# Two decoder layers on eight Trainium2 cores: a gate product ahead of a wait, both norm moments first, a residual sum sooner, ring chunks in sixths

## The chip, the cores and the metric

The kernel runs on the 8 cores of one Trainium2 chip, as one launch. Each core works alone on one batch element's 512 tokens (two cores share an element and each writes half of its rows); there is no traffic between cores. The metric is the device time of the slowest core in microseconds. An execution is profiled as well, and its rows are from core 5, the slowest of that execution, unless another core is named.

## The reference

x has shape (4, 512, 256). Two layers, each an attention and a mixture of experts, each behind a layer norm without weights and added to x:

```
x = x + L0_attn(layernorm(x))     # gated linear attention, 8 heads, chunks of 128; o normalised by head, silu gate, Wo
x = x + L0_ffn(layernorm(x))      # 8 experts of 256, "golden" routing weights from sigmoid(x @ Wr / temperature)
x = x + L1_attn(layernorm(x))     # rms norm, 16 heads with rotary positions, causal softmax, Wo, and its own residual
x = x + L1_ffn(layernorm(x))      # 16 experts of 176, 2 of 4 groups, 4 experts; and a shared expert of 352

layernorm: (x - mean) / sqrt(var + 1e-5)
experts:   h = silu(x @ W_gate) * (x @ W_up);  out = sum over experts of weight_e * (h @ W_down)
```

## The kernel before

The program is written engine by engine: five instruction streams (PE, DVE, ScalarE, POOL, SyncE), each in an order written out by hand, joined by semaphores. An engine does its stream strictly in the order of the program. Every fp32 product is made of three products of rounded operands, high and low parts (`mm3`, L71 to L73), so each operand is rounded once (the high part, mostly on ScalarE) and subtracted once (the low part, on DVE or POOL).

**First attention** (`linear_attention`). Its 512 tokens are 4 tiles of 128, taken in two halves, f = 0 and 1. At its end ScalarE takes the root of the variance by half, DVE makes y (`scaled`, L424), ScalarE rounds it (`high`, L317), DVE makes the low part (`rest`, L428), PE multiplies with Wo (`projected`), and DVE adds the product to x (`added`, L455). `added(0)` is the last step of this stage on DVE, `added(1)` is called from inside the next stage.

**Experts** (`experts`) is one function for both layers: first with four tiles (HT = 2 tiles in a half, n = 512 tokens, chunks run ahead: 4), then with two (HT = 1, n = 256, ahead 8). Each half f has its layer norm: `moments` (L693, L697, L700), ScalarE's root (L650, L652), `normalised` (three small operations from L705, then xhat, L709). PE transposes xhat (`transposed`, L817), ScalarE rounds that (xT_hi, L655), DVE takes the low part (xT_lo, L714), PE multiplies with the router (`routed`, L823). Between these steps PE runs keep-clock matmuls whose results nobody reads: two (L80) behind each of the waits for "stats", "var_eps" and "rstd0" of a half, all in front of that half's `transposed`. Then come DVE's long chain of routing weights (it ends with wx, L750) and beside it PE's gate and up products of the first chunks. wx is transposed on PE (L855), copied by ScalarE (wT, L676), and `spread` (L800) gives each chunk's weights to all partitions; spread m waits for the scaling of an earlier chunk. `gated` (L732) multiplies silu(gate) with up, L763 scales by the weights, L756 takes the low part of h, `down` multiplies with W_down. PE takes up(c + ahead) and down(c - 1) in turn.

**The weights' ring.** SyncE loads one 128x768 chunk a time (`WeightStream.load`), ScalarE rounds it (`high`, L158), POOL subtracts (`low`, L164), whole or in pieces. POOL's stream: its part of the first attention, the first router, five chunks in thirds (SOON = 5), the sixth chunk once both xhat halves are done, chunks 6 and 7 once the routing weights are done, then layer 1's weights and the rest.

**SyncE** waits for both residual sums of the first attention (x_out at 2) before it issues layer 1's loads and the further chunks.

Of the kernel before, what the change touches and what calls it, by code (L numbers as in the profile page):

```python
# [123 lines left out]
class WeightStream:  # L124
# [22 lines left out]
    def of(self, c):  # L147
        return self.slots[self.slot[c]]
# [26 lines left out]
def linear_attention(nc, ctx, kept, x, psum, con, s, dram, weights, stream):  # L175
# [9 lines left out]
    HT = T // 2  # L185
# [140 lines left out]
    def vector(dve):  # L326
# [94 lines left out]
        def scaled(f):  # L421
            dve.wait_ge(s["gated"], f + 1)
            dve.wait_ge(s["o_rstd"], f + 1)
            dve.tensor_tensor(y[:, :, of(f)], sg[:, :, of(f)], rs[:, :, of(f)], ALU.mult).then_inc(s["y"], 1)  # L424

        def rest(f):
            dve.wait_ge(s["y_hi"], f + 1)
            dve.tensor_tensor(y_lo[:, :, of(f)], y[:, :, of(f)], y_hi[:, :, of(f)].bitcast(f32), ALU.subtract).then_inc(s["y_lo"], 1)  # L428
# [16 lines left out]
        gated(1)  # L445
        rest(0)
        scaled(1)
        rest(1)
        added(dve, 0)

    def added(dve, f):

        xf = x[:, CH * f:CH * (f + 1), :].rearrange("p i d -> p (i d)")
        dve.wait_ge(s["wo_psum"], f + 1)
        dve.tensor_tensor(xf, xf, bank(f), ALU.add).then_inc(s["x_out"], 1)  # L455

    def tensor(pe):
# [131 lines left out]
        projected(1)  # L589

    return {"sync": sync, "gpsimd": gpsimd, "scalar": scalar, "vector": vector, "tensor": tensor, "added": added}


def experts(nc, ctx, kept, tag, x, tiles, psum, con, conb, stream, first_chunk, chunks, small, n_exp, route_weights, early, rounded, ahead):
# [3 lines left out]
    HT = tiles // 2  # L598
# [44 lines left out]
    turned = lambda f: bank(2 + f)[:, 0:KC * HT * P].rearrange("p (k t) -> p k t", k=KC)  # L643

    spare = (conb[:, M_ID:M_ID + P], conb[:, M_Q:M_Q + T])

    def scalar(act):
        for f in range(2):
# [38 lines left out]
    def vector(dve, x_ready, add_second):  # L687
        step = Chain(dve, s["chain"])

        def moments(f):  # L690
            dve.wait_ge(x_ready, f + 1)
            for i in range(f * HT, (f + 1) * HT):
                last = dve.bn_stats(st[:, i, :], x[:, i, :])  # L693
            last.then_inc(s["stats"], 1)
            dve.wait_ge(s["stats"], f + 1)
            for i in range(f * HT, (f + 1) * HT):
                last = dve.bn_aggr(mv[:, i, :], st[:, i, :])  # L697
            last.then_inc(s["moments"], 1)
            dve.wait_ge(s["moments"], f + 1)
            dve.tensor_scalar(ve[:, tiles_of(f)], mv[:, tiles_of(f), 1], EPS, None, ALU.add).then_inc(s["var_eps"], 1)  # L700

        def normalised(f):
            of_half = tiles_of(f)
            dve.wait_ge(s["rstd0"], f + 1)
            step(dve.scalar_tensor_tensor(n1[:, of_half], r0[:, of_half], -0.5, r0[:, of_half], ALU.mult, ALU.mult))  # L705
            step(dve.tensor_tensor(n2[:, of_half], n1[:, of_half], ve[:, of_half], ALU.mult))
            step(dve.scalar_tensor_tensor(rstd[:, of_half], n2[:, of_half], 1.5, r0[:, of_half], ALU.add, ALU.mult))
            for i in range(f * HT, (f + 1) * HT):
                last = dve.tensor_scalar(xhat[:, i, :], x[:, i, :], mv[:, i, 0:1], rstd[:, i:i + 1], ALU.subtract, ALU.mult)  # L709
            last.then_inc(s["xhat"], 1)  # L710

        def rest(f):
            dve.wait_ge(s["xT_hi"], f + 1)
            dve.tensor_tensor(xT_lo[:, :, of(f)], turned(f), xT_hi[:, :, of(f)].bitcast(f32), ALU.subtract).then_inc(s["xT_lo"], 1)  # L714

        moments(0)
        add_second(dve, 1)
        normalised(0)
        moments(1)
        normalised(1)  # L720
        rest(0)
        rest(1)
        step(dve.memset(wx[:, :, 3 * n_exp:], 0.0))
        if n_exp == E1:
            step(dve.memset(wx[:, :, 3 * E1:3 * E1 + 1], 1.0))

        def gated(c):
            dve.wait_ge(s["up_psum"], c + 1)
            dve.wait_ge(s["silu"], c + 1)
            if c >= NG:  # L730
                dve.wait_ge(s["scaled"], c - NG + 1)
            dve.tensor_tensor(gat[c % NG][:, :], up_at(c), sil[c % DEEP][:, :], ALU.mult).then_inc(s["gated"], 1)  # L732

        beside = iter(range(ahead - 1))

        def meanwhile():

            for c in beside:
                return gated(c)

        dve.wait_ge(small_in, small_dmas)
        w = routing["vector"](dve, step, logits, side, meanwhile)

        parts = [wx[:, :, k * n_exp:(k + 1) * n_exp] for k in range(3)]
        left = (routing["rest0"], routing["rest1"])
        step(dve.tensor_copy(parts[0], w))
        step(dve.tensor_tensor(left[0][:, :, :], w, parts[0], ALU.subtract))
        step(dve.tensor_copy(parts[1], left[0][:, :, :]))
        step(dve.tensor_tensor(left[1][:, :, :], left[0][:, :, :], parts[1], ALU.subtract))
        dve.tensor_copy(parts[2], left[1][:, :, :]).then_inc(s["wx"], 1)  # L750
        for c in beside:
            gated(c)

        def low(c):
            dve.wait_ge(s["h_hi"], c + 1)
            dve.tensor_tensor(h_lo[c % HB][:, :], h[c % HB][:, :], h_hi[c % HB][:, :].bitcast(f32), ALU.subtract).then_inc(s["h_lo"], 1)  # L756

        for c in range(chunks):
            dve.wait_ge(s["gated"], c + 1)
            dve.wait_ge(s["spread_psum"], spread_of[c] + 1)  # L760
            if c >= HB:
                dve.wait_ge(s["h_lo"], c - HB + 1)
            dve.tensor_tensor(h[c % HB][:, :], bank(6 + spread_of[c] % 2)[:, 0:n], gat[c % NG][:, :], ALU.mult).then_inc(s["scaled"], 1)  # L763
            if c >= 1:
                low(c - 1)
            if c + ahead - 1 < chunks:
                gated(c + ahead - 1)
        low(chunks - 1)
# [8 lines left out]
    def tensor(pe):  # L777
        def product(c, name, tt=slice(0, n), done=True):

            slot = stream.of(first_chunk + c)  # L780
            pe.wait_ge(stream.s["low"], first_chunk + c + 1)
            out, at, used = (gate_at(c), 0, "silu") if name == "gate_psum" else (up_at(c), KC * P, "gated")
            if c >= DEEP:
                pe.wait_ge(s[used if n == T else "gated"], c - DEEP + 1)
            for k in range(KC):
                cc = slice(at + k * P, at + (k + 1) * P)
                last = mm3(pe, out[:, tt], slot.hi[:, cc], slot.lo[:, cc], xT_hi[:, k, tt], xT_lo[:, k, tt], k == 0, k == KC - 1)
            if done:
                last.then_inc(s[name], 1)

        def up(c, tt=slice(0, n), done=True):
            product(c, "gate_psum", tt, done)
            product(c, "up_psum", tt, done)
# [37 lines left out]
                last = pe.matmul(logits[:, i * n_exp:(i + 1) * n_exp], lgT[:, i * P:(i + 1) * P], fold, start=(i == 0), stop=True, skip_group_check=True)  # L831
            last.then_inc(s["logits"], 1)

        by_half = HT > 1
        pe.wait_ge(small_in, small_dmas)
        for f in range(2):
            for step in ("stats", "var_eps", "rstd0"):
# [12 lines left out]
        product(0, "up_psum")  # L850
        for c in range(1, ahead):
            up(c)
        pe.wait_ge(s["wx"], 1)
        for i in range(tiles):
            last = pe.transpose(bank(7)[0:WR, :].bitcast(bf16)[:, i * P:(i + 1) * P], wx[:, i, :], conb[:, M_ID:M_ID + P])  # L855
        last.then_inc(s["wT_psum"], 1)
        product(ahead, "gate_psum")
        pe.wait_ge(s["wT"], 1)
        spread(0)
        spread(1)  # L860
        product(ahead, "up_psum")
        for c in range(chunks):
            if c + 2 < chunks:
                spread(c + 2)
# [737 lines left out]
def build(nc, dram, out):  # L1602
    outer = ExitStack()
    with outer:
# [8 lines left out]
        stream = WeightStream(nc, outer, lasting, dram)  # L1613
# [40 lines left out]
        with nc.Block() as block:  # L1654
# [21 lines left out]
            @block.gpsimd  # L1676
            def _(pool):
                attention0["gpsimd"](pool)
                experts0["gpsimd"](pool)
                for c in range(SOON):  # L1680
                    stream.low(pool, c, 3)
                pool.wait_ge(experts0["xhat"], 2)
                stream.low(pool, SOON)
                pool.wait_ge(experts0["routed"], 1)
                for c in range(SOON + 1, RING):
                    stream.low(pool, c)
                split_rotary_weights(pool)
                for c in range(RING, CH0):
                    stream.low(pool, c)
                pool.wait_ge(stream.s["used"], 1)  # L1690
                for sem in first:
                    last = pool.sem_clear(sem)
                last.then_inc(cleared, 1)
                pad_rotary(pool)
                for c in range(CH0, CH0 + NEXT):
                    stream.low(pool, c, 6)
                pool.wait_ge(stream.s["used"], CH0)
                attention1["gpsimd"](pool)
                experts1["gpsimd"](pool)
                stream.low(pool, CH0 + RING, 6)  # L1700
                pool.wait_ge(experts1["routed"], 1)
                for c in range(CH0 + RING + 1, CH0 + CH1):
                    stream.low(pool, c)
# [156 lines left out]
```

## Time and profile before

| | |
|---|---|
| median of 3 runs (lowest to highest) | 256.55 us (256.22 to 257.5) |
| the profiled execution, its own time | 256.54 us |
| its span, slowest core (core 5); all cores | 254.2 us; 251.9 to 254.2 us |
| PE busy | 234.5 us, 92% of the span |
| DVE, ScalarE, POOL busy | 180.7, 127.2 and 123.6 us |
| mean granted TensorE clock, by core | 0.990 to 0.999 |

The page gives busy time by engine, and the chain that ended last: followed back from the last instruction, at each step to what released it. The timeline lists an engine's instructions by start and duration, and in brackets how long the engine was idle before one and what ended that wait. Independent operations of one engine overlap at their edges by up to 0.1 us, so pitches are taken from start to start. The granted clock is a share of 2.4 GHz: 0.50 is the lower level, 1.2 GHz.

### The profile page before, as it was taken

The numbers are of one execution on the slowest core, as the hardware profiler recorded it, in microseconds if no ns is written. First come the engines' busy times: TensorE is split into PE (matmuls) and PEld (weight loads), VectorE is DVE, ScalarE is ACT, GpSimd is POOL, SyncE is SP. The second block draws the span as 40 slices with busy tenths as digits, with TensorE's granted clock in tenths as the row PEclk, the third lists the DMA queues.
The fourth block names the chain that finished last, engine by engine and source line by source line (L and its number), as shares of the span: only waits on it lengthen the run. The fifth ranks groups of instructions, "written<-read, shape, count | busy, mean of one in ns | idle before, by whom it ended". The sixth has DMA issues, their size and how long they took to land.

```text
span 254.2 us, 4692 instructions; the slowest of 8 cores (251.9 to 254.2 us)
## 1 busy us (share of the span) xinstructions
PE 234.5 (92%) x1686; PEld 186.5 (73%) x1686; DVE 180.7 (71%) x443; ACT 127.2 (50%) x251; POOL 123.6 (49%) x137
## 2 busy tenths in 40 slices
PE   7598998799999999999899999989979989999994
PEld 2577865487787888889378545655738979999993
DVE  2879777667895758555868787882576989965472
ACT  2479963252435344437151357857425466666341
POOL 7318860202998444449600368205514079998200
PEclk9799999999999999999999999999999999999999
DMA  6999400970033241427600000000049405660001
GB/s 143 285 319 295 159 3 0 274 233 3 0 86 102 63 124 64 125 62 170 204 0 0 3 0 1 4 0 4 0 140 259 160 1 143 177 163 19 3 0 41
DMA packets 10166, 24.35 MB, mean 96 GB/s; under 512 B 1824, under 2 KB 3360, under 8 KB 10016
## 3 DMA queue, kind: packets, MB, share of 16 engines
q1 hardware_dynamic: 10144, 24.07, 32.5%
q8 instruction: 13, 0.21, 0.3%
q14 instruction: 9, 0.07, 0.1%
HBM read 23.80 MB, written 0.26 MB: 95 GB/s over the span
## 4 chain that ended last, share of the span: by engine, by line
PE 62%; DVE 20%; POOL 7%; ACT 5%; issue 3%; DMA 2%; SPq 0%; DVEq 0%; ACTq 0%
PE psum L71 14%; PE psum L72 13%; PE psum L73 13%; PE psum L80 3%; PE psum L1423 3%; POOL ring_lo L164 2%; PE psum L1461 2%; PE psum L1447 2%; DMA x<-in_x 2%; DVE psum L1272 2%; PE psum L527 2%; PE psum L800 2%; POOL l_w_lo L117 2%; DVE x_gat L732 1%; PE psum L1450 1%
## 5 line engine op out<-in xcount | busy, mean ns | idle before, releaser
L164 POOL TENSOR_TENSOR ring_lo<-ring_raw,ring_hi 128x128 fp32r<-128x128 f32 (+2 forms) x96 | 88.0, 950 | 59.7 <-ACT ring_hi L158 26.5
L71 PE MATMUL psum<-x_xT_hi,ring_hi 128*128 128x256 f32 (+1 forms) x166 | 56.8, 342 | 0.4 <-POOL ring_lo L164 0.4
L72 PE MATMUL psum<-x_xT_lo,ring_hi 128*128 128x256 f32 (+1 forms) x166 | 53.5, 323 | 0.0
L73 PE MATMUL psum<-x_xT_hi,ring_lo 128*128 128x256 f32 (+1 forms) x166 | 53.5, 322 | 0.0
L756 DVE TENSOR_TENSOR x_h_lo<-x_h,x_h_hi 128x256 fp32r<-128x256 f32 (+1 forms) x41 | 42.1, 1027 | 1.6 <-ACT x_h_hi L681 1.6
L663 ACT ACTIVATE x_sil<-psum 128x256 f32<-128x256 f32 (+1 forms) x41 | 18.9, 466 | 44.6 <-PE psum L73 44.5
L732 DVE TENSOR_TENSOR x_gat<-psum,x_sil 128x256 f32<-128x256 f32 (+1 forms) x41 | 21.5, 525 | 24.0 <-PE psum L73 23.3
L158 ACT ACTIVATE ring_hi<-ring_raw 128x768 fp32r<-128x768 f32 x41 | 33.6, 838 | 5.0 <-DMA ring_raw<-in_f 5.0
L71 PEld LDWEIGHTS psum<-x_xT_hi,ring_hi 128*128 128x128 f32 x166 | 31.5, 190 | 3.2 <-POOL ring_lo L164 0.7
L73 PEld LDWEIGHTS psum<-x_xT_hi,ring_lo 128*128 128x128 f32 x166 | 31.2, 188 | 2.8
L72 PEld LDWEIGHTS psum<-x_xT_lo,ring_hi 128*128 128x128 f32 x166 | 31.4, 189 | 2.3
L71 PE MATMUL psum<-ring_hi,x_h_hi 128*128 128x256 f32 x114 | 32.7, 287 | 0.0
L72 PE MATMUL psum<-ring_lo,x_h_hi 128*128 128x256 f32 x114 | 31.9, 279 | 0.0
L73 PE MATMUL psum<-ring_hi,x_h_lo 128*128 128x256 f32 x114 | 31.7, 278 | 0.0
L681 ACT ACTIVATE x_h_hi<-x_h 128x256 fp32r<-128x256 f32 (+1 forms) x41 | 20.3, 496 | 8.1 <-DVE x_h L763 4.7
L763 DVE TENSOR_TENSOR x_h<-psum,x_gat 128x256 f32<-128x256 f32 (+1 forms) x41 | 21.3, 519 | 3.2 <-PE psum L800 3.0
L80 PE MATMUL psum<-conb 128*128 128x512 bf16 (+1 forms) x85 | 21.6, 380 | 1.0 <-DVE x L775 0.8
L71 PEld LDWEIGHTS psum<-ring_hi,x_h_hi 128*128 128x128 f32 x114 | 21.5, 189 | 0.7 <-DVE x_h_lo L756 0.2
L72 PEld LDWEIGHTS psum<-ring_lo,x_h_hi 128*128 128x128 f32 x114 | 21.5, 188 | 0.5
L73 PEld LDWEIGHTS psum<-ring_hi,x_h_lo 128*128 128x128 f32 x114 | 21.4, 188 | 0.0
L1272 DVE CUSTOM_DVE_ANT_0 psum<-psum,conb 128x512 f32<-128x512 f32 (+1 forms) x32 | 17.3, 579 | 2.4 <-PE psum L1423 2.3
L1142 ACT ACTIVATE a_prob<-psum 128x512 f32<-128x512 f32 x24 | 14.2, 597 | 8.0 <-PE psum L1450 7.9
(307 smaller groups left out, 413.7 us busy)
## 6 DMA issues: line engine op xcount, KB each, us to landing
ring_raw<-in_f SPq DMA_DIRECT2D x41, 384.0 KB, 4.7
l_rope<-in_rope SPq DMA_DIRECT2D x1, 1092.5 KB, 10.7
e_sel<-in_sel SPq DMA_DIRECT2D x1, 800.0 KB, 12.8
l_w_raw<-in_w SPq DMA_DIRECT2D x1, 768.0 KB, 5.5
con<-in_con SPq DMA_DIRECT2D x1, 528.5 KB, 7.7
x<-in_x SPq DMA_DIRECT2D x2, 256.0 KB, 4.2
a_w_raw<-in_w SPq DMA_DIRECT2D x1, 512.0 KB, 7.5
e_sel<-in_sel SPq DMA_DIRECT2D x1, 512.0 KB, 8.4
```

Source lines behind the costliest of these rows:

```text
L71: pe.matmul(out, w_hi, x_hi, start=first, stop=False, skip_group_check=True)
L72: pe.matmul(out, w_hi, x_lo, start=False, stop=False, skip_group_check=True)
L73: return pe.matmul(out, w_lo, x_hi, start=False, stop=last, skip_group_check=True)
L80: pe.matmul(unread, left, right, start=True, stop=True, skip_group_check=True)
L158: act.activation(self.of(c).hi[:, :], self.of(c).raw[:, :], ACT.Copy).then_inc(self.s["high"], 1)
L164: last = pool.tensor_tensor(self.of(c).lo[:, part], self.of(c).raw[:, part], self.of(c).hi[:, part].bitcast(f32), ALU.subtract)
L663: act.activation(sil[c % DEEP][:, :], gate_at(c), ACT.Silu).then_inc(s["silu"], 1)
L681: act.activation(h_hi[c % HB][:, :], h[c % HB][:, :], ACT.Copy).then_inc(s["h_hi"], 1)
L732: dve.tensor_tensor(gat[c % NG][:, :], up_at(c), sil[c % DEEP][:, :], ALU.mult).then_inc(s["gated"], 1)
L756: dve.tensor_tensor(h_lo[c % HB][:, :], h[c % HB][:, :], h_hi[c % HB][:, :].bitcast(f32), ALU.subtract).then_inc(s["h_lo"], 1)
L763: dve.tensor_tensor(h[c % HB][:, :], bank(6 + spread_of[c] % 2)[:, 0:n], gat[c % NG][:, :], ALU.mult).then_inc(s["scaled"], 1)
L1272: last = dve.tensor_tensor_reduce(score, score, later, 1.0, -BIG, ALU.add, ALU.max, mx[:, slot, h:h + 1])
```

## The change

Five edits. (1) DVE calls `added(dve, 0)` ahead of `rest(1)` instead of behind it. (2) In the experts with more than one tile in a half, DVE does moments of both halves first and normalises then; the second experts (one tile in a half) keep the old order. (3) In the second experts, PE does the gate product of chunk `ahead` in front of the wait for the routing weights' wx, and its up product between their transpose and the wait for wT, where the gate product stood; the first experts keep the old order. (4) `by_half` is defined earlier, for the use in both. (5) POOL takes the first five ring chunks in six pieces each instead of three.

```diff
@@ linear_attention, vector @@
         gated(1)
         rest(0)
         scaled(1)
+        added(dve, 0)
         rest(1)
-        added(dve, 0)
@@ experts @@
     spare = (conb[:, M_ID:M_ID + P], conb[:, M_Q:M_Q + T])
+    by_half = HT > 1
@@ experts, vector @@
         moments(0)
         add_second(dve, 1)
-        normalised(0)
-        moments(1)
+        if by_half:
+            moments(1)
+            normalised(0)
+        else:
+            normalised(0)
+            moments(1)
         normalised(1)
         rest(0)
         rest(1)
@@ experts, tensor @@
-        by_half = HT > 1
         pe.wait_ge(small_in, small_dmas)
...
         for c in range(1, ahead):
             up(c)
+        if not by_half:
+            product(ahead, "gate_psum")
         pe.wait_ge(s["wx"], 1)
         for i in range(tiles):
             last = pe.transpose(bank(7)[0:WR, :].bitcast(bf16)[:, i * P:(i + 1) * P], wx[:, i, :], conb[:, M_ID:M_ID + P])
         last.then_inc(s["wT_psum"], 1)
-        product(ahead, "gate_psum")
+        product(ahead, "gate_psum" if by_half else "up_psum")
         pe.wait_ge(s["wT"], 1)
         spread(0)
         spread(1)
-        product(ahead, "up_psum")
+        if by_half:
+            product(ahead, "up_psum")
@@ build, gpsimd @@
                 for c in range(SOON):
-                    stream.low(pool, c, 3)
+                    stream.low(pool, c, 6)
                 pool.wait_ge(experts0["xhat"], 2)
```

## Rows read from the trace of the kernel before

**Rows 1.** The page: the chain that ended last, by engine.
```profile
PE 62%; DVE 20%; POOL 7%; ACT 5%; issue 3%; DMA 2%; SPq 0%; DVEq 0%; ACTq 0%
```

**Rows 2.** Timeline of DVE, 39 to 50 us: start, us, operation [idle before, releaser].
```profile
40.55 0.69 DVE L428 TENSOR_TENSOR a_y_lo<-a_y,a_y_hi 128x512 fp32r<-128x512 f32 x1 [0.70 <-ACT a_y_hi L317]
41.16 0.68 DVE L455 TENSOR_TENSOR x<-x,psum 128x512 f32<-128x512 f32 x1
41.87 0.75 DVE L693 BATCH_NORM_STATS2 x_st<-x 128x6 f32<-128x256 f32 x2
...
43.02 0.68 DVE L455 TENSOR_TENSOR x<-x,psum 128x512 f32<-128x512 f32 x1
...
44.21 0.73 DVE L709 TENSOR_SCALAR x_xhat<-x,x_mv,x_rstd 128x256 f32<-128x256 f32 x2
44.86 0.74 DVE L693 BATCH_NORM_STATS2 x_st<-x 128x6 f32<-128x256 f32 x2
...
46.59 0.16 DVE L705 SCALAR_TENSOR_TENSOR x_n<-x_r 128x2 f32<-128x2 f32 x1 [0.51 <-ACT x_r L652]
...
47.18 0.73 DVE L709 TENSOR_SCALAR x_xhat<-x,x_mv,x_rstd 128x256 f32<-128x256 f32 x2
```

**Rows 3.** Timeline of PE, the same stretch (x6: six matmuls merged).
```profile
39.75 0.63 PE L80 MATMUL psum<-a_w_hi 128*128 128x512 f32 x2
...
42.82 1.47 PE L80 MATMUL psum<-conb 128*128 128x512 bf16 x6
45.00 0.66 PE L817 MATMUL psum<-con,x_xhat 128*128 128x128 f32 x4 [0.71 <-DVE x_xhat L709]
45.66 1.56 PE L80 MATMUL psum<-conb 128*128 128x512 bf16 x6
47.98 0.66 PE L817 MATMUL psum<-con,x_xhat 128*128 128x128 f32 x4 [0.75 <-DVE x_xhat L709]
```

**Rows 4.** Timeline of PE, first attention's first transposes: cores 3, 2, 6, 7, 5.
```profile
7.67 0.65 PE L467 MATMUL psum<-con,a_xhat 128*128 128x128 f32 x4 [1.31 <-DMA con<-in_con]
...
8.53 1.39 PE L467 MATMUL psum<-con,a_xhat 128*128 128x128 f32 x8 [1.42 <-DMA con<-in_con]
...
8.69 0.66 PE L467 MATMUL psum<-con,a_xhat 128*128 128x128 f32 x4 [1.54 <-DMA con<-in_con]
...
8.73 1.97 PE L467 MATMUL psum<-con,a_xhat 128*128 128x128 f32 x8 [2.67 <-DMA con<-in_con]
...
8.72 0.84 PE L467 MATMUL psum<-con,a_xhat 128*128 128x128 f32 x4 [2.25 <-DVE a_xhat L350]
```

**Rows 5.** The list of cores: span and mean granted clock.
```profile
core 2: 253.1 us, clock 0.999
core 3: 251.9 us, clock 0.999
...
core 5: 254.2 us, clock 0.993
```

**Rows 6.** Stretches of core 5: length, busy by engine, granted clock, DMA share, GB/s.
```profile
9.00:12.00 3.00, 2.69 (x14) 2.29 (x12) 2.48 (x7) 1.58 (x3) 1.70 (x3) 0.50 1.01 324
12.00:15.00 3.00, 2.68 (x18) 2.38 (x17) 2.00 (x7) 0.90 (x3) 1.51 (x2) 0.93 0.86 265
```

**Rows 7.** Timeline of PE, 203.5 to 207.2 us, second experts.
```profile
204.66 0.29 PE L855 MATMUL psum<-conb,x_wx 128*128 128x128 bf16 x2 [0.78 <-DVE x_wx L750]
...
205.55 0.39 PE L800 MATMUL psum<-x_wT,e_sel 128*128 128x256 bf16 x2
...
207.08 0.28 PE L800 MATMUL psum<-x_wT,e_sel 128*128 128x256 bf16 x1 [0.31 <-DVE x_h L763]
```

**Rows 8.** Timeline of POOL's ring pieces, and of DVE at 37 and 115 us.
```profile
29.27 6.62 POOL L164 TENSOR_TENSOR ring_lo<-ring_raw,ring_hi 128x256 fp32r<-128x256 f32 x9 [1.25 <-ACT ring_hi L158]
...
113.10 11.85 POOL L164 TENSOR_TENSOR ring_lo<-ring_raw,ring_hi 128x128 fp32r<-128x128 f32 x24 [0.67 <-ACT ring_hi L158]
...
37.49 0.69 DVE L428 TENSOR_TENSOR a_y_lo<-a_y,a_y_hi 128x512 fp32r<-128x512 f32 x1
...
115.06 0.77 DVE L756 TENSOR_TENSOR x_h_lo<-x_h,x_h_hi 128x512 fp32r<-128x512 f32 x1
```

## The prediction, made before the changed kernel ran

> **What bounds the kernel now.** I read the page's chain by engine first, then the chain's stretches in time. TensorE (PE) holds 62% of the chain and VectorE (DVE) 20% [rows 1]; GpSimd (POOL), which carries part of this change, holds 7%. So an edit pays only where PE stands idle for DVE. The change touches four places, and I looked at each in the timeline of the engine that waits there.
>
> The first is the seam between the first attention and the first experts, from 39.9 to 50 us. DVE is in the chain through all of it: it waits 0.70 us for y_hi, does rest(1) (L428), then added(0) (L455), both halves' statistics, and waits 0.51 us for ScalarE's root before the second half's normalisation, which starts at 47.18 [rows 2]. PE follows: its transposes of the second half start at 47.98, after 0.75 us of waiting, and everything behind them in the first experts is PE's own dense work or hangs on the routing [rows 3]. The second place is the start of the second experts (204.7 to 207.1), the third POOL's first five ring chunks (23.8 to 35.9).
>
> **1. added(0) ahead of rest(1).** added(0) needs the first half's product. PE starts its keep-clock matmuls behind that product at 39.75; at the other half they start at 42.82 and DVE's sum at 43.02 [rows 2, 3], 0.20 later, so added(0) could start at 39.75 + 0.20 = 39.95. It starts the next DVE operation 0.61 later (as rest(1) to added(0): 41.16 - 40.55), so rest(1) can start at 40.56 against 40.55 now: the sum fits into the 0.70 us of waiting. moments(0) starts 0.6 us sooner. But added(1) waits for PE's second product, and that starts when rest(1) is done, as before. The 0.20 us between 42.82 and 43.02 says that added(1) already starts when PE lets it. It stays at 43.03. So the 0.6 us are won in front of added(1) and waited away there: added(1) is what is late next. Cost or gain on the path: 0.0; if the sum started 0.1 late, all of that would be added.
>
> **2. Both moments first, four-tile case.** From added(1) at 43.03 the order becomes moments(1), normalised(0), normalised(1). Start-to-start pitches of now: sum to statistics 41.87 - 41.16 = 0.71 (the start 41.87 is that of the first statistics after the sum; 44.86 is the same operation for the second half); moments(1) lasts 44.86 to 46.08, where DVE's 0.51 us of waiting begins (46.59 - 0.51), thus 1.22; newton to xhat 47.18 - 46.59 = 0.59; xhat to the next operation 44.86 - 44.21 = 0.65 [rows 2]. So moments(1) starts at 43.74 and ends at 44.96; normalised(0) can start about 0.08 before that, its root having been ready for long: newton at 44.88, xhat(0) at 45.47, done 46.20; newton(1) at 46.12, xhat(1) at 46.71, done 47.44. The second half's xhat comes 47.91 - 47.44 = 0.47 us sooner, since ScalarE's root hides beside normalised(0). The first half's comes 46.20 - 44.94 = 1.26 us later.
>
> That first half is what PE is fed with. PE's program is fixed: six keep-clock matmuls, transposed(0), two keep-clock matmuls behind each of the waits for stats(1), var_eps(1) and rstd0(1), transposed(1). Now the second six lie between the two transposes in time that DVE needs anyway, in [rows 3] from 45.66 on. Afterwards transposed(0) starts at 46.20 + 0.06 = 46.26 (the 0.06 is 45.00 against 44.94 now) and takes 0.66, to 46.92; all three waits are met by then, and the six run back to back: from the first six, five pitches and one 0.38 us duration make 1.47, so a pitch is 0.22 and six take 1.31. They end at 48.23. **transposed(1) starts at 48.23 instead of 47.98: 0.25 us later, though its data came 0.47 us sooner.** Bounds: if PE starts the keep-clock matmuls 0.52 instead of 0.66 behind the transposes, it is 0.1; nothing makes it more than 0.3. I take 0.25. xT_hi(1), xT_lo(1), the router's product and the routing weights all move with it, and so do POOL's chunks behind the routing wait and the whole PE-bound remainder. xT_lo(0), 0.1 us behind xhat(1), stays ahead of PE. SyncE waits for the second sum alone, which stays at 43.7, so the layer-1 loads start as now.
>
> **3. The clock.** PE is idle from 44.29 (42.82 + 1.47) to 46.26, thus 1.97 us, where it is idle 0.71 us now [rows 3]. This kernel has one other place with the same shape: keep-clock matmuls, an idle stretch, the transposes of the first attention. Its idle time differs from core to core. Cores 3 and 2 had 1.31 and 1.42 us and kept the clock; cores 6 and 7 had 1.54 and 2.67 us, the shortest and longest of the six that lost it, and core 5 had 2.25 [rows 4]. In the list of cores those two show a mean granted clock of 0.999, core 5 0.993 [rows 5]. On core 5 the clock was at its lower level, 1.2 GHz (0.50), through 9 to 12 us, and 0.93 on the mean of the next three, so it was low for some 3.4 us (3.0 + 0.07 x 3 / 0.5) [rows 6]. A stretch of 1.97 us lies among the ones that lost it. I expect the clock to fall at the seam on some of the cores in nearly every execution, and the slowest core counts. While it is low, PE's work takes twice as long. What stands there for PE is the six keep-clock matmuls (1.31, becoming 2.6) and transposes (0.66; core 5's first at 8.72 took 0.84 with the fall on its way, so I estimate 1.1 for all of it at the lower level), and then the router and gate products, which are done just before xT_lo(1) comes. A fall ahead of the keep-clock matmuls costs 1.3 + about 0.3; one in their middle 0.7 + 0.45 and some 0.4 on the products. More than 3.4 / 2 = 1.7 can't be lost in one such stretch. With part 2's 0.25 that is 1.3 (a late fall) to 1.9. I take **+1.7 in all**. Bounds of the term: 0 (it holds on every core) to 1.7 on top of the 0.25.
>
> **4. The gate product ahead of the routing weights' wait (two-tile case).** PE is idle 0.78 us before the weights' transpose at 204.66, and a 128x256 product is six matmuls of about 0.12, 0.70 us: it fits. But the up product then stands where the gate product stood, between that transpose and the spreads, so these stay at 205.55; and the fourth spread, behind which PE's next product is queued, starts at 207.08 because DVE's second scaling ends then, with PE idle 0.31 us before it [rows 7]. The chain transposes, wT, spread, scaling, gating, scaling is untouched. PE's idle time moves from one side of it to the other: 0.78 + 0.31 becomes 0.08 + 1.01. **Worth 0.0**; at best 0.1.
>
> **5. Sixths.** Fifteen 128x256 instructions become thirty of 128x128. Nine thirds took 6.62 us, 0.74 each; sixths later in this kernel take 0.49 (24 in 11.85) [rows 8]. Three chunks then take 18 x 0.49 = 8.9 instead of 6.6 us, and POOL ends at 38.2 instead of 35.9 if it starts at 29.3. PE wants the first of them only behind its transposes at 47.98 [rows 3]: almost 10 us of cover. What DVE wins beside shorter pieces it gives back waiting for ScalarE, as in the 0.70 us before rest(1) [rows 2]. It newly meets POOL at rest(0) (37.49, 0.69 us) [rows 8]. Sixths beside the same kind of operation cost it 0.08 (0.77 against 0.69), and that delays the first product, added(0) and rest(1) by as much, since part 1 used up the slack. 0 to 0.08; I take 0.
>
> The port rule of the Trainium skill (SBUF — State Buffer, Who interferes with whom) prices this higher: a DVE operation with two SBUF inputs and a GpSimd one that reads SBUF hold one port pair in turn, for a whole instruction. The row with 0.77 speaks against a whole wait there. By that rule rest(0) could wait for one piece.
>
> **The rivals.** (a) **The clock holds on the late cores.** For it: 1.97 us is not far over 1.42, and dense work follows sooner than at the start. Then only 0.25 is left: 256.54 + 0.25 = **256.8**. (b) **The other side: the 0.78 us before the weights' transpose is really filled.** If the fourth spread were not late for DVE, the 0.70 of the product would be saved, and if PE began the six matmuls early enough, the 0.47 as well: 256.54 - 0.70 = **255.8**, with both 255.4. It decides at scaling(1) ending before 206.4 instead of 207.0; the 0.31 us of idle in front of the fourth spread speaks against it, on every core. (c) **POOL's pieces hold rest(0).** A whole piece of 0.49 in front of rest(0) passes through added(0) and rest(1): 256.54 + 0.25 + 0.49 = **257.3** without the clock. This is the port rule of the Trainium skill's page SBUF — State Buffer, named above. (d) **The change doesn't do what it says**: the branch could miss its case. The diff's four-tile test is the one that now guards the half products, so this has no chance of note.
>
> **How the numbers follow.** The profiled execution took 256.54 (span 254.2, 2.3 around it), the median of the runs is 256.55: no correction. Clock falls: 256.54 + 1.7 = **258.2** (own range 257.8 to 258.7), chance 0.60. (a) 0.25, (c) 0.05, (b) 0.10. The range 256.4 to 258.8 takes in the first three. Half a per cent, 1.3 us, is about what a measurement of this kernel can tell from no change. Slower by more than that (over 257.8) is nearly all of the first case: 0.58. Faster by more needs (b) with more than it has: 0.03. The rest, 0.39, is within.
>
> **What would show it.** Part 1: DVE's L455 at about 39.95, L428 still at 40.56. Part 2: the second xhat near 46.7, PE's six keep-clock matmuls in one block directly in front of transposes that start at 48.2 or later. Part 3: a granted clock of 0.50 somewhere in 46 to 51 on several cores, mean clocks near 0.985, and cores that keep it about 1.5 us ahead. Part 4: the fourth spread still 2.4 us behind the weights' transpose. Part 5: POOL busy to 37 or 38. I am wrong if PE's transposes of the second half start before 47.9, or if the clock stays at 1.00 there on all cores.

## The result, and the profile after

The changed kernel takes **258.0 us** (median of 9 runs) where the kernel before, run beside it, takes 256.36 (9 runs): the medians are 1.64 us apart. The ratio is 1.0053, 95% interval 1.0037 to 1.0069, or about 1.4 us: a small loss, clear of noise. The profiled execution took 257.8 with a span of 255.6. The forecast was 258.2. In some executions of any of these kernels (one of the nine here, 283.31 us, and most of those of E1 to E8) some cores run the later part at a granted clock of 0.81; the ratios leave them out, and for E1 to E3 and E5 to E8 only the stages and cores ahead of that are read, no totals.

The page's chain by engine [rows 1], and the granted clock in 40 slices of core 0, the slowest:

```profile
PE 65%; DVE 19%; POOL 7%; ACT 4%; issue 3%; DMA 2%; SPq 0%; DVEq 0%; ACTq 0%
...
PEclk9799999799999999999999999999999999999999
```

PE has more of the chain, and there are two dips of the clock: the one of the start, which cores of the kernel before show too, and a second in the eighth slice (45 to 51 us). The list of cores [rows 5] falls into two groups:

```profile
core 0: 255.6 us, clock 0.987
...
core 5: 252.8 us, clock 0.999
...
core 7: 255.0 us, clock 0.986
```

Cores 0, 1, 2 and 7 stand at 0.986 or 0.987 with spans of 255.0 to 255.6, the others at 0.998 to 1.000 with 252.3 to 253.9. The eight executions behind the ratio agree: 32 of their 64 cores have a mean clock of 0.984 to 0.987, and in each of the eight the slowest core is one of these (before, in 29 executions: 7 of 232 cores). I read the seam on one core of each group. DVE's timeline on core 5, then on core 0 (the last three rows) [rows 2]:

```profile
38.29 0.69 DVE L424 TENSOR_TENSOR a_y<-a_sg,a_rs 128x512 f32<-128x512 f32 x1 [0.81 <-ACT a_rs L313]
39.23 0.69 DVE L455 TENSOR_TENSOR x<-x,psum 128x512 f32<-128x512 f32 x1 [0.26 <-PE psum L73]
39.84 0.68 DVE L428 TENSOR_TENSOR a_y_lo<-a_y,a_y_hi 128x512 fp32r<-128x512 f32 x1
...
42.30 0.69 DVE L455 TENSOR_TENSOR x<-x,psum 128x512 f32<-128x512 f32 x1 [0.62 <-PE psum L73]
...
44.74 0.73 DVE L710 TENSOR_SCALAR x_xhat<-x,x_mv,x_rstd 128x256 f32<-128x256 f32 x2
...
45.97 0.74 DVE L710 TENSOR_SCALAR x_xhat<-x,x_mv,x_rstd 128x256 f32<-128x256 f32 x2
...
36.28 0.86 DVE L424 TENSOR_TENSOR a_y<-a_sg,a_rs 128x512 f32<-128x512 f32 x1 [2.04 <-ACT a_rs L313]
...
39.34 0.69 DVE L424 TENSOR_TENSOR a_y<-a_sg,a_rs 128x512 f32<-128x512 f32 x1 [0.81 <-ACT a_rs L313]
...
43.36 0.69 DVE L455 TENSOR_TENSOR x<-x,psum 128x512 f32<-128x512 f32 x1 [0.62 <-PE psum L73]
```

The order is the one foreseen: added(0) fits into the wait in front of rest(1), and added(1) now waits 0.62 us for PE; the two xhats come 2.44 and 3.67 us behind it (forecast 2.44 and 3.68). PE's timeline, core 5 first, then core 0 from 46.60 on [rows 3]:

```profile
42.10 1.47 PE L80 MATMUL psum<-conb 128*128 128x512 bf16 x6
45.53 0.66 PE L822 MATMUL psum<-con,x_xhat 128*128 128x128 f32 x4 [1.96 <-DVE x_xhat L710]
46.02 1.46 PE L80 MATMUL psum<-conb 128*128 128x512 bf16 x6
47.32 0.60 PE L822 MATMUL psum<-con,x_xhat 128*128 128x128 f32 x4
...
49.33 0.29 PE L828 MATMUL psum<-x_xT_hi,e_router 128*16 128x256 f32 x1 [0.24 <-DVE x_xT_lo L715]
...
46.60 0.66 PE L822 MATMUL psum<-con,x_xhat 128*128 128x128 f32 x4 [1.97 <-DVE x_xhat L710]
47.09 2.40 PE L80 MATMUL psum<-conb 128*128 128x512 bf16 x6
49.29 1.06 PE L822 MATMUL psum<-con,x_xhat 128*128 128x128 f32 x4
51.77 0.29 PE L828 MATMUL psum<-x_xT_hi,e_router 128*16 128x256 f32 x1
```

Both cores idle 1.96 or 1.97 us in front of transposed(0). On core 5 the six keep-clock matmuls take 1.46; on core 0 they take 2.40. The stretches of core 0 (length, busy by engine, granted clock, DMA share, GB/s) [rows 6] show why: 2.4 GHz before and after, 1.2 GHz between.

```profile
46.00:47.00 1.00, 0.40 (x4) 0.40 (x5) 0.93 (x5) 0.00 (x0) 0.00 (x0) 1.00 0.39 92
48.00:49.00 1.00, 1.00 (x4) 0.44 (x3) 0.62 (x1) 0.00 (x0) 1.00 (x1) 0.50 1.21 244
51.00:52.00 1.00, 1.00 (x9) 0.83 (x9) 0.95 (x3) 0.00 (x0) 0.00 (x0) 1.00 1.12 254
```

Below I measure **the seam** from added(1), DVE's second L455, to PE's router product of the second half, on each core. Before, it is 7.02 or 7.03 us on all eight. After, it is 7.03 to 7.05 on the four cores that kept the clock and 8.41, 8.27, 8.27 and 8.68 on cores 0, 1, 2 and 7. In front of it, from scaled(1) (the second L424) to added(1), it is 3.85 to 3.87 us before and 4.01 to 4.05 after; core 5 of before and core 0 of after have 3.86 and 4.02. The two ends before, on core 5 (added(1) at 43.02 [rows 2]):

```profile
39.16 0.69 DVE L424 TENSOR_TENSOR a_y<-a_sg,a_rs 128x512 f32<-128x512 f32 x1 [0.98 <-ACT a_rs L313]
...
50.05 0.29 PE L823 MATMUL psum<-x_xT_hi,e_router 128*16 128x256 f32 x1
```

POOL's pieces on core 0 [rows 8], and PE at the second experts on core 5 [rows 7], where the last write of wx starts at 203.74:

```profile
29.46 8.42 POOL L164 TENSOR_TENSOR ring_lo<-ring_raw,ring_hi 128x128 fp32r<-128x128 f32 x18 [0.40 <-ACT ring_hi L158]
```

```profile
203.97 0.29 PE L861 MATMUL psum<-conb,x_wx 128*128 128x128 bf16 x2
...
204.86 0.39 PE L805 MATMUL psum<-x_wT,e_sel 128*128 128x256 bf16 x2
205.73 0.28 PE L805 MATMUL psum<-x_wT,e_sel 128*128 128x256 bf16 x1 [0.48 <-DVE x_h L768]
206.39 0.28 PE L805 MATMUL psum<-x_wT,e_sel 128*128 128x256 bf16 x1 [0.38 <-DVE x_h L768]
```

The 0.78 us of idle time before the weights' transpose is gone. In its place stand 0.48 and 0.38 us before the third and fourth spread, and the fourth still starts 2.65 us behind wx (before: 207.08 against 204.43, also 2.65).

### The profile page after: what moved, and what is told of

Read it like the earlier page. It is cut to its first block, busy times and chain, and to the rows that moved or that the text cites. A ratio compares the mean times of both kernels' runs of the same rounds, so it can differ in the third digit from the quotient of the medians.

```text
span 255.6 us, 4699 instructions; the slowest of 8 cores (252.3 to 255.6 us)
## 1 busy us (share of the span) xinstructions
PE 235.5 (92%) x1678; PEld 188.0 (74%) x1686; DVE 182.2 (71%) x443; ACT 127.7 (50%) x251; POOL 126.3 (49%) x152
## 4 chain that ended last, share of the span: by engine, by line
PE 65%; DVE 19%; POOL 7%; ACT 4%; issue 3%; DMA 2%; SPq 0%; DVEq 0%; ACTq 0%
PE psum L71 15%; PE psum L72 14%; PE psum L73 14%; PE psum L80 4%; PE psum L1430 3%; POOL ring_lo L164 2%; PE psum L1468 2%; PE psum L1454 2%; DVE psum L1279 2%; DMA x<-in_x 2%; PE psum L527 2%; POOL l_w_lo L117 2%; PE psum L805 1%; DVE x_gat L737 1%; PE psum L1457 1%
## 5 line engine op out<-in xcount | busy, mean ns | idle before, releaser
L164 POOL TENSOR_TENSOR ring_lo<-ring_raw,ring_hi 128x128 fp32r<-128x128 f32 (+1 forms) x111 | 90.6, 851 | 58.7 <-ACT ring_hi L158 25.7
L761 DVE TENSOR_TENSOR x_h_lo<-x_h,x_h_hi 128x256 fp32r<-128x256 f32 (+1 forms) x41 | 44.0, 1074 | 1.8 <-ACT x_h_hi L682 1.8
L80 PE MATMUL psum<-conb 128*128 128x512 bf16 x81 | 21.5, 393 | 1.4 <-DVE x L780 1.0
```

The costliest lines, as they stand in the source:

```text
L80: pe.matmul(unread, left, right, start=True, stop=True, skip_group_check=True)
L164: last = pool.tensor_tensor(self.of(c).lo[:, part], self.of(c).raw[:, part], self.of(c).hi[:, part].bitcast(f32), ALU.subtract)
```

## The experiments

E9 to E12 are set against 256.43 us for the kernel before (29 runs).

**E1, the order of the moments alone.** On the kernel before:

```
+    by_half = HT > 1
...
-        normalised(0)
-        moments(1)
+        if by_half:
+            moments(1)
+            normalised(0)
+        else:
+            normalised(0)
+            moments(1)
         normalised(1)
```

> Only the first experts' order moments(1) before normalised(0) is taken over; the sum, the gate product and the thirds stay as before. Theory (PE is idle 1.97 us in front of the first half's transposes, and the granted clock falls to 1.2 GHz there on some cores): 257.8 us, +1.4 on before; from the second residual sum to the second half's router product 7.03 us on cores that keep the clock, 8.3 to 8.7 on those that lose it. Rival (the loss comes from the other edits, the sum or the sixths): 256.4 us and a clock of 1.00 from 42 to 52 us on all cores.

The seam is 7.04 or 7.05 us on cores 0, 3 and 6 and 8.25 to 8.72 on the other five. With the clock held it is at most 0.03 longer than before. scaled(1) to added(1) is 3.86, as before.

**E2, all but the moments.** The changed kernel, with the edit of E1 undone:

```
-        if by_half:
-            moments(1)
-            normalised(0)
-        else:
-            normalised(0)
-            moments(1)
+        normalised(0)
+        moments(1)
```

> The changed kernel with the first experts' order put back. Theory: 256.5 us, +0.16 on before from the later second residual sum (4.02 instead of 3.86 us behind the last y), clock 1.00 in the seam on all cores, and nothing from the gate product. Rival (the other edits carry the loss): 257.8 us. Rival of the gate product (its 0.70 us is saved): 255.8 us.

PE's timeline of E2, core 3 (added(1) at 42.75):

```profile
49.77 0.29 PE L824 MATMUL psum<-x_xT_hi,e_router 128*16 128x256 f32 x1
```

The seam is 7.01 to 7.03 on all eight cores, with the clock at 2.4 GHz there. E1 has the order of the moments alone and falls, E2 has all the rest and doesn't: the fall comes with that order. But 4.00 to 4.03 us in front of it stays: that 0.16 belongs to one of the other parts. (The ratio of E2, 1.0044 with an interval of 0.9891 to 1.0197, is too wide to say anything.)

**E3 and E5, keep the clock in the gap.** The changed kernel; PE does both halves' keep-clock matmuls before transposed(0). E5 repeats E3.

```
             for step in ("stats", "var_eps", "rstd0"):
                 pe.wait_ge(s[step], f + 1)
                 keep_clock(pe, bank(5), *spare)
-            transposed(f)
+            if not by_half:
+                transposed(f)
+        if by_half:
+            transposed(0)
+            transposed(1)
```

> The changed kernel, but PE does the second half's six keep-clock matmuls in front of the first half's transposes, where the new order leaves it idle. Theory: the longest idle time at the seam is under 1 us, the clock holds on all cores, and the second half's transposes start as soon as its xhat is done, 4.5 us behind the second residual sum instead of 5.0: 256.36 + 0.16 - 0.49 = 256.0 us. Rival (the clock falls for another reason, such as DVE's or the transfers' activity): 0.50 between 45 and 51 us on some cores still, 257.2 us or more.

> The kernel of e3 once more, on another chip, for its time: in e3 the cores showed 6.58 us from the second residual sum to the second half's router product, on all eight. Theory: 256.36 + 0.16 - 0.45 = 256.1 us, thus 1.9 us less than the changed kernel. Rival (what is won at the seam is given back later, at POOL's chunks): 256.5 us.

PE's timeline of E5, core 5 (added(1) at 43.00), and below it the stretch that was PE's gap:

```profile
44.54 1.56 PE L80 MATMUL psum<-conb 128*128 128x512 bf16 x6 [0.26 <-DVE x_st L694]
46.24 0.65 PE L822 MATMUL psum<-con,x_xhat 128*128 128x128 f32 x4
47.48 0.66 PE L822 MATMUL psum<-con,x_xhat 128*128 128x128 f32 x4 [0.58 <-DVE x_xhat L710]
...
49.58 0.28 PE L828 MATMUL psum<-x_xT_hi,e_router 128*16 128x256 f32 x1
```

```profile
45.00:48.00 3.00, 2.28 (x13) 1.06 (x12) 2.64 (x11) 1.00 (x3) 0.50 (x1) 1.00 0.56 197
```

No idle time is over 0.58 us, the clock stays at 2.4 GHz, and the seam is 6.56 to 6.58 on all eight cores in both runs: 0.45 shorter than before. The second xhat comes 0.48 us sooner (3.68 instead of 4.16 behind added(1)), and now PE can use it: its own order had hidden the gain. Neither run has a time to compare.

**E4, the gap without the new order.** The kernel before, with the three waits and the keep-clock matmuls of the second half left out (only work that nobody reads):

```
         for f in range(2):
-            for step in ("stats", "var_eps", "rstd0"):
-                pe.wait_ge(s[step], f + 1)
-                keep_clock(pe, bank(5), *spare)
+            if f == 0 or not by_half:
+                for step in ("stats", "var_eps", "rstd0"):
+                    pe.wait_ge(s[step], f + 1)
+                    keep_clock(pe, bank(5), *spare)
             transposed(f)
```

> The kernel before, without the second half's six keep-clock matmuls in the first experts; nothing else is changed, DVE's order is the old one. PE then does the first transposes and is idle for 2.3 us. Theory (idle PE, not the new order, costs the clock): 0.50 behind 46 us on some cores, and 257.3 to 257.8 us. Rival (the loss is made by the new order's back-to-back matmuls): 256.4 us and a clock of 1.00.

PE's timeline of E4, core 1:

```profile
44.23 0.66 PE L817 MATMUL psum<-con,x_xhat 128*128 128x128 f32 x4 [0.71 <-DVE x_xhat L709]
47.20 1.12 PE L817 MATMUL psum<-con,x_xhat 128*128 128x128 f32 x4 [2.32 <-DVE x_xhat L709]
```

Here the order of the moments is that of before, and PE is idle 0.71 and 2.32 us with four transposes between. Six of eight cores lost the clock, and from added(1) to the first wx they take 19.51 to 19.88 us where the other two take 18.60 and 18.61 (before: 18.60 to 18.62). So idle time on PE makes the fall, not what DVE does meanwhile. Its time stays open: the two of its four runs that enter a ratio gave 256.55 and 258.23 us, and the expected 257.3 to 257.8 is neither shown nor excluded.

**E6, where the 0.16 us comes from.** E5 with thirds again:

```
                 for c in range(SOON):
-                    stream.low(pool, c, 6)
+                    stream.low(pool, c, 3)
```

> The kernel of e5 with GpSimd's first five ring chunks in thirds again. Theory (the sixths run on until 38 us, hold DVE's y of the first half by 0.17 us, and the early sum passes that on): y in 0.69 us, the second residual sum 3.86 us behind the last y, and 255.9 us. Rival (the 0.16 us is the early sum's own): 4.02 us still, 256.1 us.

DVE's timeline of E6, core 3:

```profile
35.31 0.69 DVE L424 TENSOR_TENSOR a_y<-a_sg,a_rs 128x512 f32<-128x512 f32 x1 [1.67 <-ACT a_rs L313]
...
38.36 0.69 DVE L424 TENSOR_TENSOR a_y<-a_sg,a_rs 128x512 f32<-128x512 f32 x1 [0.97 <-ACT a_rs L313]
...
42.21 0.69 DVE L455 TENSOR_TENSOR x<-x,psum 128x512 f32<-128x512 f32 x1 [0.61 <-PE psum L73]
```

scaled(0) is back at 0.69 us, and scaled(1) to added(1) takes 3.84 or 3.85 on all cores. The sixths are needed for the 0.16; E10 asks whether they are enough.

**E7, the gate product alone.** The kernel before, with that edit alone:

```
         for c in range(1, ahead):
             up(c)
+        if not by_half:
+            product(ahead, "gate_psum")
         pe.wait_ge(s["wx"], 1)
...
-        product(ahead, "gate_psum")
+        product(ahead, "gate_psum" if by_half else "up_psum")
         pe.wait_ge(s["wT"], 1)
         spread(0)
         spread(1)
-        product(ahead, "up_psum")
+        if by_half:
+            product(ahead, "up_psum")
```

> The kernel before with the gate product ahead of the routing weights' wait in the second experts, and nothing else. Theory: the same time as before, 256.4 us, and 2.65 us from wx to the fourth spread as before; PE's idle time only changes its place. Rival (0.70 us of PE's work is hidden): 255.7 us.

PE's timeline of E7, core 3, where the last write of wx starts at 204.31:

```profile
206.30 0.28 PE L801 MATMUL psum<-x_wT,e_sel 128*128 128x256 bf16 x1 [0.48 <-DVE x_h L764]
206.97 0.28 PE L801 MATMUL psum<-x_wT,e_sel 128*128 128x256 bf16 x1 [0.38 <-DVE x_h L764]
```

On cores 2 to 7, which have the full clock there, the fourth spread starts 2.65 or 2.66 us behind wx, behind waits of 0.48 and 0.38, as in the changed kernel. The edit shortens nothing at this place, alone as little as with the others.

**E8, free the spreads.** E6, with the up product behind the first two spreads, so that nothing but the weights' own chain is ahead of them:

```
-        product(ahead, "gate_psum" if by_half else "up_psum")
+        if by_half:
+            product(ahead, "gate_psum")
         pe.wait_ge(s["wT"], 1)
         spread(0)
         spread(1)
-        if by_half:
-            product(ahead, "up_psum")
+        product(ahead, "up_psum")
```

> The kernel of e6, but in the second experts the up product stands behind the first two spreads, so that nothing stands between the weights' transpose and the spreads, and PE has it to do while DVE scales. Theory: the spreads start when wT is there, 0.12 us sooner, and the fourth spread is 2.53 instead of 2.65 us behind wx: 255.8 us. Rival (ScalarE's copy is what they wait for): 2.65 us and 255.9 us.

PE's timeline of E8, core 3, where the last write of wx starts at 202.55:

```profile
203.55 0.39 PE L805 MATMUL psum<-x_wT,e_sel 128*128 128x256 bf16 x2 [0.48 <-ACT x_wT L677]
...
205.08 0.28 PE L805 MATMUL psum<-x_wT,e_sel 128*128 128x256 bf16 x1 [0.32 <-DVE x_h L768]
```

The first spreads come 1.00 behind wx instead of 1.12, the fourth 2.53 instead of 2.65: 0.12 us. In front of the fourth it still waits for DVE.

**E9, the best of these.** The kernel of E8 again, for its time; its diff against the changed kernel is that of E3, E6 and E8 together.

> The kernel of e8 once more, for its time against the kernel before. Theory: 0.45 us from the seam and 0.12 us from the spreads, 256.36 - 0.57 = 255.8 us, ratio 0.998. Rival (what is won is swallowed by the half of the cores whose first clock fall comes at the start anyway): 256.3 us, ratio 1.000.

256.08 us, ratio 0.9992 (0.998 to 1.0004). The seam is 6.57 to 6.59 on every core. By its pieces it should gain 0.45 + 0.12 = 0.57. The median says 0.35, and the interval of the ratio takes in 1, so no gain in time is shown; the span of the slowest core, averaged over the runs, is 0.38 shorter (253.98 against 254.36). What became of the rest stays open.

**E10, sixths alone.** On the kernel before:

```
                 for c in range(SOON):
-                    stream.low(pool, c, 3)
+                    stream.low(pool, c, 6)
```

> The kernel before with the sixths alone. Theory: the y of the first half takes 0.86 instead of 0.69 us, since GpSimd is still at it, but the last y to the second residual sum stays 3.86 us, because the first half has slack when the sum is not early: 256.4 us, no difference. Rival (the longer y is itself on the path): 4.02 us and 256.5 us.

DVE's timeline of E10, core 3:

```profile
35.65 0.86 DVE L424 TENSOR_TENSOR a_y<-a_sg,a_rs 128x512 f32<-128x512 f32 x1 [2.04 <-ACT a_rs L313]
...
40.10 0.69 DVE L428 TENSOR_TENSOR a_y_lo<-a_y,a_y_hi 128x512 fp32r<-128x512 f32 x1 [0.70 <-ACT a_y_hi L317]
...
42.57 0.68 DVE L455 TENSOR_TENSOR x<-x,psum 128x512 f32<-128x512 f32 x1
```

256.43 us, ratio 1.0002 (0.9989 to 1.0015). scaled(0) takes its 0.86 here too, yet scaled(1) to added(1) is 3.86 (3.86 or 3.87 on all cores): added(0) stands behind rest(1), and rest(1) starts behind its own 0.70 us of waiting, so a late first half is absorbed. So the 0.16 us at this place needs both, the sixths and the early sum.

**E11 and E12, the clock's share in time.** E11 is the kernel before with the edits of E1 and E3; E12 is E1 again.

> The kernel before with two things: moments(1) ahead of normalised(0) in the first experts, and PE's second six keep-clock matmuls ahead of the first transposes. Theory: 6.58 instead of 7.03 us behind the second residual sum on all cores, clock 1.00: 255.9 us, so the edit that made the change slower is worth having once the clock is held. Rival (it needs the early sum): 7.0 us and 256.4 us.

> The kernel of e1 once more, for its time. Theory: 257.8 us, ratio 1.0055, as in e1 five of eight cores needed 8.25 to 8.72 us instead of 7.04 behind the second residual sum. Rival (the slowest core is mostly one that kept the clock): 256.5 us, ratio 1.000.

E12 takes 257.72 us, ratio 1.0058 (1.0043 to 1.0073); E11 takes 256.27, ratio 0.9996 (0.9981 to 1.0012). They differ only in where PE does six keep-clock matmuls, and that is worth 1.45 us. The clock's own price is nearer to the 1.29 us between E12 and the kernel before, whose seam is as long as that of E12's cores that keep the clock; the 1.45 also holds the second transposes' earlier start. PE's timeline of E12, core 1 (added(1) at 43.10):

```profile
46.34 0.68 PE L822 MATMUL psum<-con,x_xhat 128*128 128x128 f32 x4 [1.99 <-DVE x_xhat L710]
46.83 2.74 PE L80 MATMUL psum<-conb 128*128 128x512 bf16 x6
49.36 1.04 PE L822 MATMUL psum<-con,x_xhat 128*128 128x128 f32 x4
...
51.82 0.29 PE L828 MATMUL psum<-x_xT_hi,e_router 128*16 128x256 f32 x1 [0.24 <-DVE x_xT_lo L715]
```

At the seam the clock fell on cores 0, 1, 2, 4 and 6, whose seams take 8.25 to 8.72 us; on the other three they take 7.03 or 7.04. In E11 the seam is 6.56 or 6.57 on all cores, as here on core 4 (added(1) at 42.65):

```profile
49.22 0.27 PE L828 MATMUL psum<-x_xT_hi,e_router 128*16 128x256 f32 x1
```

The 255.9 us expected of E11 did not come: its ratio shows no gain. Over its twelve executions 8 of 96 cores have a mean clock of 0.984 to 0.987 (E12: 22 of 48 in six); the profiled execution has no such core, so whether the clock fell at the seam in those is not known.

## Why the prediction held, and where its steps missed

Against core 5 of before, the slowest there, core 0 of after starts the last sum of the kernel 1.80 us later (252.38 against 250.58). It reached scaled(1) 0.18 later; scaled(1) to added(1) adds 0.16, the seam 1.38, all behind it 0.08. The two middle terms are the change's, 1.54 us, and the medians are 1.64 apart.

**Step 1** was right in that the sum gains nothing: added(1) waits 0.62 us for PE. Its second half ("if the sum started 0.1 late, all of that would be added") came true, with step 5: with sixths the sum starts 0.94 to 0.99 us behind scaled(1), with thirds (E6) 0.78 to 0.80, which is the forecast's 39.95 against 39.16.

**Step 2** was mis-sized. The order on PE came as described, six keep-clock matmuls in one block directly in front of transposed(1), and xhat came within 0.01 us of the forecast. The 0.25 us it charged is 0.06 at the transposes (47.32 is 5.02 behind added(1); before, 4.96) and 0.00 to 0.03 at the router's product. The keep-clock matmuls start 0.49 instead of 0.66 us behind the transposes (46.02 against 45.53), which the text had as its lower bound of 0.1; they hold transposed(1) back 1.30, as forecast. And transposed(1), now right behind dense work, takes 0.60 us where it took 0.66 behind a wait [rows 3], so it ends 5.62 behind added(1) in both kernels. On the cores where the clock fell, that block takes up to nearly twice as long (2.40 and 2.74 in the rows shown).

**Step 3** held in mechanism, place and nearly in size: 1.2 to 1.7 us on a core that falls, within its bound of 1.7, and 1.38 on the slowest, where the forecast of 1.7 had 1.45 for it. The clock fell on four of eight cores in the changed kernel, on five in E1 and on five in E12, and the slowest core of the changed kernel and of E12 is one of them, which is why a fall on some cores is enough for the time. E2 (order undone, no fall), E4 (order of before, gaps of 0.71 and 2.32 us, falls on six cores) and E11 against E12 (gap filled, 1.45 us back) leave no other cause for the fall than PE's idle time. But its rule for who falls was wrong. It sorted the cores by idle time, up to 1.42 us held and 1.54 or more lost. At the start of the changed kernel core 6 idled 2.05 us and held, core 2 idled 1.65 and lost, in this order:

```profile
9.26 0.99 PE L467 MATMUL psum<-con,a_xhat 128*128 128x128 f32 x7 [2.05 <-DMA con<-in_con]
...
8.57 0.63 PE L467 MATMUL psum<-con,a_xhat 128*128 128x128 f32 x4 [1.65 <-DMA con<-in_con]
```

And at the seam all eight idled 1.96 or 1.97 and four fell. In these profiles no core fell at the seam with gaps of up to 0.76 us, and some did with 1.97; which ones, the length doesn't say, and what does was not settled. In this profile it was the four that had fallen at the start too; in E1 cores 3 and 6 fell at the start only and core 4 at the seam only.

**Step 4** was right in its 0.0, with the idle time moved across the weights' transpose. It had all of it, 1.01 us, in front of the fourth spread; it came as 0.48 before the third and 0.38 before the fourth.

**Step 5** took 0 and gave 0 to 0.08 as bounds; it measured 0.16. It had looked for the meeting at rest(0). POOL's pieces end at 37.88 on core 0, and rest(0) starts there at 37.84 and takes its 0.69. It is scaled(0) that meets them, at 36.28, 0.86 instead of 0.69 us. Once the first half is late by 0.17, the early sum has no slack to take it up, as the text said of added(0), and rest(1) follows. POOL's two pieces beside scaled(0), core 0:

```profile
L164 POOL TENSOR_TENSOR ring_lo<-ring_raw,ring_hi x2: 467/692/918, 36.1 to 36.5; 128x128 fp32r<-128x128 f32 x2
```

The one from 36.1 takes 0.47 us and is under way when scaled(0) starts; the next, from 36.5, takes 0.92, where the median piece takes 0.46. So each engine held the other up for a while, and rival (c), a whole piece in front of rest(0), would have been 0.46. The Trainium skill (SBUF — State Buffer, Who interferes with whom) states that a DVE instruction with two SBUF inputs contends with a GpSimd instruction that reads SBUF, and that the shared port pair is an exclusive lock. The trace agrees: scaled(0) has two such inputs and is longer by 0.17 us, no more than the 0.2 to 0.3 that are left of the piece under way.

So the total came out near the forecast partly because 0.25 was charged where 0.00 to 0.06 was due, and 0 where 0.16 was. Rival (a) came true on four cores, and those are not the cores that end last.

## What to carry to other kernels

When an edit shortens the busy engine's wait by moving work ahead of it, read what that engine does with fixed-order filler: here 0.45 us of gain and 1.4 us of loss hung on whether six keep-clock matmuls stood before or behind four transposes (and the 0.45 is the stage's; in time it was not shown). Where all cores must finish, a risk that hits one core in two is a cost in nearly every execution: here in all eight of the ratio. And two edits that are each free (sixths, the early sum) can cost together, when one uses up the slack that hid the other.

## What was not expected of the hardware

The same gap of 1.97 us, with the same matmuls around it, drops one core to 1.2 GHz and not its neighbour, in one execution; per fall it costs 1.2 to 1.7 us. Six 128x512 matmuls in the gap held 2.4 GHz on all eight cores, in each of the six profiled executions (E3, E5, E6, E8, E9, E11), also on cores that had fallen at the start. Mean clocks of 0.984 to 0.987 come from two falls of some 3.4 us in one execution, at the start and at the seam, or from one of twice the length: in E12 core 5 kept the clock at the seam and was low from 8.2 to about 15 us, mean clock 0.985.
